# Output projection of two images in one matmul, and f's bias added outside TensorE

**Profile.** The page is one execution under the profiler, slowest core; times in us unless marked ns, Lnnn a source line. Parts: engine busy times, 40 slices in busy tenths (PEclk is TensorE's granted clock), DMA queues, the critical chain, the costliest instruction groups (busy, mean ns, idle before and its releaser), DMA issues.

```text
span 157.5 us, 2429 instructions
## 1 busy us (share of the span) xinstructions
PE 145.3 (92%) x752; PEld 95.7 (61%) x752; DVE 120.6 (77%) x372; ACT 71.0 (45%) x124; POOL 57.5 (37%) x55
## 2 busy tenths in 40 slices
PE   2689868999978999999999999999999999999992
PEld 1367746879956784744746747557566466474462
DVE  6575899398874989999998898896698585575651
ACT  3636957363556654434544238244243354253300
POOL 4000598022530500067268056335053533233630
PEclk9978999999999999999999999999999999999998
DMA  2236670000000004970039900994000029930001
GB/s 69 69 102 198 197 170 6 0 0 0 4 0 0 0 10 140 233 165 1 0 110 228 203 6 12 245 226 91 0 4 0 2 71 225 232 84 4 2 0 33
DMA packets 14354, 12.39 MB, mean 79 GB/s; under 512 B 3844, under 2 KB 10244, under 8 KB 14340
## 3 DMA queue, kind: packets, MB, share of 16 engines
q1 hardware_dynamic: 14180, 12.22, 32.2%
q10 hardware_dynamic: 160, 0.00, 0.1%
HBM read 11.56 MB, written 0.66 MB: 78 GB/s over the span
## 4 chain that ended last, share of the span: by engine, by line
PE 85%; DVE 7%; SPq 2%; ACT 2%; issue 1%; DMA 1%
PE bank L777 82%; DVE neg_max L628 3%; SPq L335 1%; DMA bias_row<-in_L_conv_bg_dram 1%; DVE ks L607 1%; SPq L341 1%; PE bank L885 1%; DVE zs L686 1%; PE bank L859 1%; PE bank L794 1%; ACT zs L506 0%; DVE v_sb L622 0%; SPq L346 0%; ACT probs L501 0%; DVE xs L588 0%
## 5 line engine op out<-in xcount | busy, mean ns | idle before, releaser
L521 ACT ACTIVATE sil<-bank 128x512 f32<-128x512 f32 x64 | 38.2, 599 | 49.7 <-PE bank L777 49.6
L743 DVE TENSOR_TENSOR probs<-sil,bank 128x512 f32<-128x512 f32 x64 | 43.2, 682 | 15.5 <-ACT sil L521 15.2
L439 POOL TENSOR_TENSOR acc<-acc,xo 128x512 f32<-128x512 f32 x26 | 33.7, 1295 | 56.7 <-DVE xo L762 56.3
L777 PE MATMUL bank<-zs,w_hi 128*128 128x512 f32 x128 | 54.0, 422 | 0.0
L777 PE MATMUL bank<-zs,w_lo 128*128 128x512 f32 x128 | 50.5, 395 | 0.0
L777 PEld LDWEIGHTS bank<-zs,w_hi 128*128 128x128 f32 x128 | 24.2, 189 | 17.8 <-issue 10.5
L777 PE MATMUL bank<-probs,w_sb 128*64 128x512 f32 x128 | 31.4, 605 | 0.0
L777 PEld LDWEIGHTS bank<-zs,w_lo 128*128 128x128 f32 x128 | 24.1, 189 | 4.0
L762 DVE TENSOR_TENSOR xo<-bank,dd 128x512 f32<-128x512 f32 x28 | 19.2, 684 | 1.4 <-PE bank L777 1.4
L777 PEld LDWEIGHTS bank<-probs,w_sb 128*64 128x64 f32 x128 | 7.9, 136 | 15.2 <-issue 12.7
L419 POOL TENSOR_TENSOR w_lo<-dd,w_hi 128x1024 fp32r<-128x1024 f32 x4 | 9.4, 2381 | 15.2 <-ACT w_hi L481 15.2
(11 more groups left out here) (111 smaller groups left out, 169.6 us busy)
## 6 DMA issues: line engine op xcount, KB each, us to landing
dd<-dispatch_rows SPq DMA_DIRECT2D x32, 256.0 KB, 5.7
dd<-in_L_ffn_w_dram SPq DMA_DIRECT2D x16, 128.0 KB, 3.0
x_sb<-in_x_dram SPq DMA_DIRECT2D x4, 128.0 KB, 2.4
w_sb<-in_L_ffn_w_dram SPq DMA_DIRECT2D x1, 512.0 KB, 4.8
out_dram<-t SPq DMA_DIRECT2D x8, 64.0 KB, 3.9
dispatch_rows<-dT SPq DMA_DIRECT2D x4, 32.0 KB
wo_aug<-in_L_conv_Wo_dram SPq DMA_DIRECT2D x2, 2.0 KB
wo_aug<-in_L_conv_bo_dram SPq DMA_DIRECT2D x2, 0.2 KB
```

Of the source, the lines that this page charges most:

```text
L439: nc.gpsimd.tensor_tensor(acc[:, b % 2], acc[:, b % 2], xo[:, p % 2, :], ALU.add).then_inc(acc_ok, 1)
L521: nc.scalar.activation(sil[:, e % 2, :], h1_bank[e % 2][:], ACT.Silu).then_inc(sil_ok, 1)
L743: nc.vector.tensor_tensor(hid[:, e % HIDS, :], sil[:, e % 2, :], h2_bank[e % 2][:], ALU.mult).then_inc(hid_ok, 1)
L777: return nc.tensor.matmul(out_, lhsT, rhs, start=start, stop=stop)
```

**Timings so far.**

- Time, median of 3 runs: 159.47 us (159.35 to 160.53)
- Profiled execution: 159.31 us, span 157.5 us
- PE busy: 145.3 us (92%), 752 instructions
- DVE busy: 120.6 us (77%), 372 instructions
- ACT busy: 71.0 us (45%), 124 instructions
- POOL busy: 57.5 us (37%), 55 instructions
- ScalarE's table loads: 2, of 1.28 us each
- Bias matmuls of f (`bank<-ones,bias_st` 128x64): 4, 1.7 us busy
- Projections (`bank<-wo_aug,oT`): 32 records, 4.1 us busy
- Granted clock of TensorE: 0.986

**Reference program.**

```python
xf = x.reshape(b, n, c)
f = xf @ Wf + bf
g = xf @ Wg + bg
v = xf @ Wh + bh
s = jnp.einsum('bnd,bmd->bnm', g, f)
beta = jax.nn.softmax(s, axis=-1)
o = jnp.einsum('bnm,bmd->bnd', beta, v)
o = o @ Wo + bo
out = gamma[0] * o.reshape(b, h, w, c) + x
```

**Modification.** The four projections of a block (one for each tile, 65 columns) become two (one for each j, 132 columns, both images at once); the results lie in another order, and the readers `o0_den` and `o0_mult` follow it. f loses its bias matmul: ScalarE adds the bias as it writes the high half, VectorE as it writes the remainder. The bias of f now comes as a column, in two transfers, beside the row of g.

```diff
+        def projected(bk):
+            return bk[:].rearrange("p (j n) -> p j n", j=JT)[:, :, 0:IPB * (C + 2)].rearrange(
+                "p j (i c) -> p j i c", i=IPB)
...
-            for k, bias in enumerate((bf, bg)):
-                sp.dma_start(bias_row[0:1, k, :].rearrange("a (q n) -> a q n", n=QUAD)[:, :, 0:D],
-                              bias.partition_broadcast(P // QUAD).unsqueeze(0)).then_inc(brow_in, 16)
+            sp.dma_start(bias_row[:].rearrange("a (q n) -> a q n", n=QUAD)[:, :, 0:D],
+                         bg.partition_broadcast(P // QUAD).unsqueeze(0)).then_inc(brow_in, 16)
+            for q in range(IPB):
+                sp.dma_start(f_bias[QUAD * q:QUAD * q + D, 0:1], bf.rearrange("(d a) -> d a", a=1)).then_inc(brow_in, 16)
...
                 if step == "b_hi":
-                    act.wait_ge(brow_in, 16 * 2)
+                    act.wait_ge(brow_in, 16 * 3)
                     act.wait_ge(bias_zeroed, 1)
                     nc.scalar.activation(bias_st[0:1], bias_row[:], ACT.Copy).then_inc(bias_hi_ok, 1)
                 if step == "f":
                     act.wait_ge(f_ready, b + 1)
-                    split(qs[:, b], b0, f_hi_ok)
+                    nc.scalar.activation(qs[0:HALF, b], b0[0:HALF], ACT.Identity,
+                                         bias=f_bias[:, 0:1]).then_inc(f_hi_ok, 1)
...
-            nc.vector.memset(bias_row[:], 0.0).then_inc(zeroed, 1)
+            nc.vector.memset(bias_row[:], 0.0)
+            nc.vector.memset(f_bias[:], 0.0).then_inc(zeroed, 1)
...
                 if step == "f_lo":
                     dve.wait_ge(f_hi_ok, b + 1)
-                    lo_part(qs[HALF:P, b], b0, qs[:, b]).then_inc(fs_ok, 1)
+                    nc.vector.scalar_tensor_tensor(out=qs[HALF:P, b], in0=b0[0:HALF], scalar=f_bias[:, 0:1],
+                                                   in1=qs[0:HALF, b].bitcast(F32), op0=ALU.add,
+                                                   op1=ALU.subtract).then_inc(fs_ok, 1)
...
-                    did(nc.vector.reciprocal(rden[:, b], by_tile(b0[:])[:, :, C]), b, step)
+                    did(nc.vector.reciprocal(rden[:, b].rearrange("p (i j) -> p j i", i=IPB),
+                                             projected(b0)[:, :, :, C]), b, step)
                 if step == "o0_mult":
                     after(b, "o0_den")
-                    did(nc.vector.tensor_tensor(tmp[:, b], by_tile(b0[:])[:, :, 0:C], over(rden[:, b], C),
+                    did(nc.vector.tensor_tensor(by_j(tmp[:, b]), projected(b0)[:, :, :, 0:C], by_j(over(rden[:, b], C)),
                                                 ALU.mult), b, step)
...
                     if step == "f":
                         pe.wait_ge(xs_ok, b + 1)
+                    else:
                         pe.wait_ge(bias_ok, 1)
-                    k, c0, m, dst, ready = (0, F0, HALF, b0, f_ready) if step == "f" else (1, G0, P, b1, g_ready)
-                    mm(dst[0:m], bias_st[:, k, 0:m], ones[:], True, False)
-                    mm(dst[0:m], small_hi[:, c0:c0 + m], xs[:, b, :], False, False)
+                    c0, m, dst, ready = (F0, HALF, b0, f_ready) if step == "f" else (G0, P, b1, g_ready)
+                    if step == "g":
+                        mm(dst[0:m], bias_st[:], ones[:], True, False)
+                    mm(dst[0:m], small_hi[:, c0:c0 + m], xs[:, b, :], step == "f", False)
                     mm(dst[0:m], small_lo[:, c0:c0 + m], xs[:, b, :], False, True).then_inc(ready, 1)
...
-                    for t in range(T):
-                        last = mm(b0[:, t * P:t * P + C + 1], oT[:, b, col(t % JT)],
-                                  wo_aug[:, t // JT, 0:C + 1], True, True)
+                    for j in range(JT):
+                        last = mm(b0[:, j * TOK:j * TOK + IPB * (C + 2)], oT[:, b, col(j)],
+                                  wo_aug[:].rearrange("p i c -> p (i c)"), True, True)
                     last.then_inc(o0_ready, 1)
```

More of the change, by code:

```diff
@@ L88, in conv_attn_moe_kernel @@
         w_stage = sb("w_stage", [HALF, 3 * D + E])
-        bias_row = sb("bias_row", [1, 2, P])
-        bias_st = sb("bias_st", [P, 2, P], F32R)
+        bias_row = sb("bias_row", [1, P])
+        bias_st = sb("bias_st", [P, P], F32R)
         bias_v = sb("bias_v", [P, D])
+        f_bias = sb("f_bias", [HALF, 1])
         bias_r = sb("bias_r", [P, E])
```

**Predicted.** No single engine bounds the first sixty microseconds: TensorE and VectorE alternate, then TensorE nearly alone from the first expert. 159.47 - 0.35 - 0.47 = 158.65 us; predicted 158.7, between 157.6 and 159.5 us, 0.74 for within 1%.

**Effect.** Change in run time: -0.73%.

The changed kernel took 158.47 us (median of 16 runs, 158.06 to 159.62), the kernel before on the same chips 159.65 us (median of 16 runs, 159.15 to 160.6). The ratio is 0.9927, with a 95% interval of 0.9908 to 0.9945: about 1.2 us, or 0.7%, faster. The profiled execution has a span of 156.5 us, against 157.5 us.

The account below looks back on a forecast made before the run.

Parts of the forecast that it names:

- 0.35 us for the front: Before the first expert: f freed of the bias split, fewer bias matmuls, VectorE's idle 0.33 us gone; net 0.35 us gained.
- Transfers: At the start, ScalarE's `b_hi` waits for three small transfers; the third lands about 0.5 us later, delaying weights' split and `xs_lo1`.
- Bias matmuls at 0.22 us each: In f on TensorE: dropped bias matmuls save about 0.22 us each; PE gains only 0.2 us before the fourth image pair.
- VectorE's dearer half: VectorE's f halves grow from 0.68 to about 0.75 us (three-operand form); the idle 0.33 us before the last goes.
- Projection, 0.47 us once: Projection's 32 matmul records of about 0.12 us become 16, saving 0.47 us per block; VectorE gains it at the first.
- The other three projections give nothing: After the first projection, VectorE is dense, then held by GpSimd's rstd; the other three savings mostly become TensorE idle time.
- Reloads of ScalarE's table: Rival: activation with bias needs another table, 1.28 us per reload, about 163.8 us; slower by over 1% had 0.07.
- All of TensorE's savings kept: Rival: all TensorE savings (1.9 and 0.9 us) kept, giving 156.7 us; faster by over 1% had 0.19.
- Experts: From the first expert on, TensorE nearly alone bounds the kernel, and nothing changes there.

**Why the prediction was right, and where it missed.**

The change made the kernel about 1.2 us faster (159.65 to 158.47 us; ratio 0.9927, 0.9908 to 0.9945), and the main cause is the front: the first f matmul no longer waits for the split of the bias rows (7.88 us instead of 8.49), and two of the bias matmuls dropped stand in a stretch that TensorE mostly runs at half rate, at 0.43 us each. With the bias of f moved and the projection left as it was, the first matmul of g, which follows f, started at 9.81 us; with the projection merged and the bias still a matmul it started at 11.11 us, in two profiles that both ran at 1.2 GHz up to there. With the third f matmul kept and only the wait gone it was 10.56: 0.55 us of the 1.30 are the start, 0.75 the matmuls. At the first maximum, VectorE's first step of the softmax, the two profiles of the kernels before and after show 0.76 us of it. The other part is the first projection, 0.37 us. The times alone don't rank the two: beside 160.19 us for the kernel before, the moved bias alone took 159.07 us (ratio 0.9936) and the merged projection alone 159.39 us (0.9951), with intervals that overlap.

The forecast was 158.7 us, in a sum of 0.35 us for the front and 0.47 us for the projection. It started from 159.47 us for the kernel before, which measured 159.65 here; so 0.82 us of gain was forecast and 1.18 us measured. That the time came within 0.2 us is partly luck, as the first two points show:

- **Transfers (missed).** The third small transfer was to land 0.5 us later and to hold back the split of the weights and of x. It didn't: the split of the bias rows, ahead of these two, began at 6.69 us instead of 6.66. The issues of the 4-byte columns took 0.75 us for two, where the row of the other bias had taken 0.61 us for one, and by the chain of waits the last had landed 1.32 us after its issue began, where the last of the kernel before had taken 1.75. So f could start 0.61 us earlier.
- **Bias matmuls at 0.22 us each (mis-sized in most executions).** They were priced by the profile of the kernel before, in which the first f matmuls ran at full rate. In the five other profiles in which no unused matmuls were added (the changed kernel and four with parts of the change), with the bias matmul or without it, TensorE began f at half rate and stayed there until 11.5 to 14.2 us. The gain on TensorE ahead of the last block's transposes was forecast as 0.2 us, and the two profiles do show 0.16 (12.48 to 12.32), but by accident: the earlier start and the matmuls saved were nearly eaten up by the changed kernel's slower rate. With both at half rate it is 1.29 us (13.67 us with the projection alone changed, 12.38 with the bias alone). Behind it the two profiles part the other way: the four transposes of the last block took 0.35 us to the next matmul instead of 0.71, at full rate against half. That 0.36 us was in no term of the forecast; it makes most of the difference between the 0.35 us forecast for the front and the 0.76 measured.
- **VectorE's dearer half (right).** 0.74 us instead of 0.68, and the idle 0.33 us before the last one went. That ScalarE's half would cost 0.09 us more was not in the sum; it didn't show at the end.
- **Projection, 0.47 us once (right in kind, a little high).** From its start to the reciprocal it took 0.75 us instead of 1.14, and from the first maximum to the reciprocal 10.31 instead of 10.68: 0.37 to 0.39 us. The 0.12 us per record had been taken from a busy time (2.00 us) that includes the end of the pipeline; the starts lie 0.11 us apart, before and after. And after the first record, which is wider now, the next starts 0.22 us later instead of 0.16.
- **The other three projections give nothing (right, and shown).** With only the first projection merged the ratio was 0.9921 (0.9893 to 0.9949). From the first reciprocal to the first expert matmul all eight profiles have 19.90 to 19.92 us, whatever the projections were. TensorE's savings became an idle time of 0.84 us before the transposes of y, and the ln before them waits 0.81 us instead of 0.31 for GpSimd's rstd.
- **The rivals.** Reloads of ScalarE's table were to give about 163.8 us; no load was added (two, as before). All of TensorE's savings kept were to give 156.7 us; they weren't.
- **Experts (nearly right).** "Nothing changes" there: from the first expert matmul to the last addition 104.00 us before and 104.09 after. Why 0.09 us is lost stays open.

What limits the front was not in the forecast at all. With TensorE kept busy by nine unused matmuls ahead of f, the unchanged kernel took 158.49 us (ratio 0.9927, 0.9901 to 0.9954), as little as the changed one; so the slow stretch costs the kernel before about as much as the whole change brings. But with the same filling, the changed kernel, at 158.97 us, was no faster than that, and had its first maximum only 0.05 us ahead of the unchanged one (18.52 against 18.57 us), and VectorE's next remainder of `xs` came 0.23 us behind (22.96 against 22.73). There both run into ScalarE, which in its order must round the expert weights, and these land when they land: the last quarter's rounding began at 21.16 to 21.43 us in all eight profiles, whatever the front did. The transfers of the weights, not TensorE, are the next wall, and in the five profiles with the new bias transfers the rounding began at 21.32 to 21.43, in the three with the old ones at 21.16 to 21.31, a tenth of a microsecond later.

Open stays when TensorE changes its rate. The kernel before had it at full rate from 8.5 to 9.9 us and at half from there to 13.3; the kernel with only the projection merged, whose front is the same, had it at half from 8.5 to 14.2 us. Three profiles show it at half rate again later: from 23.7 to 27.1 us with the bias moved alone, from 18.7 to 22.1 with a third f matmul put back, and from 16.6 to 20.1 and 23.5 to 26.9 in the changed kernel with the unused matmuls. The two stretches that begin at 23.5 and 23.7 us cost VectorE a wait of 0.69 us each. All three kernels have the moved bias, but so have the changed kernel and the one with only block 0's projection merged, whose profiles show nothing of the kind; these few profiles can't tell what provokes it.

**What to carry to other kernels.**

Price a matmul that is taken away by the rate at which its stretch usually runs, and don't believe one profile on that: compare the distance between starts in several. When an engine is relieved at several places, follow the chain from each to the next wait; here the first of four equal savings was worth 0.37 us and the other three nothing. And before a front is shortened, look for what lands at a fixed time behind it: a transfer that the engines meet in program order caps the gain.

**What the runs showed of the hardware that was not expected.**

- TensorE's slow stretch isn't always in the row of the granted clock. In the windows of the changed kernel (busy time of each engine, then the granted clock, DMA share, GB/s) it reads 1.00:

```profile
10.50:11.50 1.00, 1.00 (x4) 0.71 (x4) 0.74 (x1) 0.40 (x2) 0.00 (x0) 1.00 0.64 189
```

  In the kernel before, the same window reads 0.50:

```profile
10.50:11.50 1.00, 1.00 (x4) 0.81 (x3) 0.90 (x2) 0.31 (x2) 0.00 (x0) 0.50 0.70 204
```

  Yet in both the matmuls of 512 columns are 0.43 us apart (9.78 and 10.20 us; 9.92 and 10.35). The distance between starts decides. The Trainium skill (TensorE: Matmul & The Clock Gate, "Seeing it yourself") warns that the recorded clock events can be unreliable; this trace agrees.
- Nine matmuls that compute nothing made a kernel of 159.7 us faster by 0.7%, because TensorE then began f at full rate. To the changed kernel they gave nothing: 158.97 us with them, 158.47 without.
